# Two routing operations between half products on VectorE, the routing weights used two steps sooner, and the shared expert's tiles split without VectorE

## What was changed

VectorE takes two routing operations in each step from step 1 on, until they are used up, where it took one in most steps. The transposes of the routing weights come in step 12 and not 13, the first routed tiles are weighed in step 13 and not 15, and the catch-up begins there. The two shared tiles are no longer copied by VectorE: ScalarE takes their high part straight from the product, GpSimd their whole low part (from when the routing weights are ready), and their down products come in step 13. The low part of the last tile is VectorE's alone. In the last four down products the two matmuls that need only the high part no longer wait for the low part. ScalarE makes the high part of the second sequence's x before it keeps a copy of x2, and half product 11 stands ahead of the second logits.

```diff
--- before.py
+++ after.py
@@ -44,14 +44,15 @@
 AFTER = 1
 SPLIT = 12
 NF = 3
-ROUTED = 15
-LATE = 15
+ROUTED = 13
+SHARED, SHARED_DOWN = 2, 13
+LATE = 13
 X2T_AT = 4
 HIGH, LOW, DOWN = 1, 2, 4
 NA = ROUTED + 1
 NT = 5
-TWICE = (3, 9, 10)
 HS = 208
+ENDING = 4
 NH = 5
 LOWS = (3, 1, 1, 6, 1, 4)
 EPS = 1e-5
@@ -271,10 +272,15 @@
 
         def weighed(p):
 
-
-            return max(p + AFTER, ROUTED + p * CATCH_UP[0] // CATCH_UP[1])
-
-        STEPS = range(weighed(NC - 1) + DOWN + 1)
+            if p < SC:
+                return SHARED + p
+            return max(p + AFTER, ROUTED + (p - SC) * CATCH_UP[0] // CATCH_UP[1])
+
+        def downed(p):
+
+            return SHARED_DOWN if p < SC else weighed(p) + DOWN
+
+        STEPS = range(downed(NC - 1) + 1)
 
         def due(e, after):
 
@@ -283,7 +289,7 @@
         def splits_at(e):
 
             return [i for i in range(EARLY, NC)
-                    if e == max(i - AHEAD, weighed(i - NW) + DOWN + 1 if i >= NW else 0)]
+                    if e == max(i - AHEAD, downed(i - NW) + 1 if i >= NW else 0)]
 
 
 
@@ -425,16 +431,20 @@
             tree()
 
             def hidden_low(q):
+                if q == 0:
+                    pool.wait_ge(rw_ready, 1)
                 pool.wait_ge(hhi_ready, q + 1)
                 if q >= NH:
                     pool.wait_ge(down_done, q - NH + 1)
-                pool.tensor_tensor(h_lo[q % NH][:, 0:HS], h_t[q % NT][:, 0:HS], h_hi[q % NH][:, 0:HS].bitcast(F32), ALU.subtract).then_inc(lop_ready, 1)
+                h, own = (a_t[q], slice(0, TB)) if q < SC else (h_t[q % NT], slice(0, HS))
+                pool.tensor_tensor(h_lo[q % NH][:, own], h[:, own], h_hi[q % NH][:, own].bitcast(F32), ALU.subtract).then_inc(lop_ready, 1)
 
             for e in STEPS:
                 for i in splits_at(e):
                     low_part(i)
                 for p in due(e, LOW):
-                    hidden_low(p)
+                    if p < NC - 1:
+                        hidden_low(p)
 
         @block.scalar
         def _(act):
@@ -574,8 +584,8 @@
                 if i < 7:
                     high_parts(1)
                 if i == 9:
+                    experts_high(1)
                     keep_x2(1)
-                    experts_high(1)
                 if i == 10:
                     score_sigmoid()
 
@@ -593,10 +603,13 @@
                         act.wait_ge(half_a, HALVES - 1 + f)
                     act.activation(s_t[f % 2], gate_ps[f % NF][:, :], ACT.Silu).then_inc(s_ready, 1)
                 for p in due(e, HIGH):
-                    act.wait_ge(h_ready, p + 1)
+                    if p < SC:
+                        act.wait_ge(half_a, SPLIT + p + 1)
+                    else:
+                        act.wait_ge(h_ready, p - SC + 1)
                     if p >= NH:
                         act.wait_ge(down_done, p - NH + 1)
-                    act.activation(h_hi[p % NH][:, :], h_t[p % NT], ACT.Copy).then_inc(hhi_ready, 1)
+                    act.activation(h_hi[p % NH][:, :], a_t[p] if p < SC else h_t[p % NT], ACT.Copy).then_inc(hhi_ready, 1)
                 if e == X2T_AT + 1:
                     act.wait_ge(x2T_ready, 1)
                     act.activation(x2T, x2_ps[:, :], ACT.Copy).then_inc(x2T_copied, 1)
@@ -848,8 +861,10 @@
                 elif e < NC:
                     dve.wait_ge(up_ready, f + 1)
                     dve.wait_ge(s_ready, f + 1)
-                    if e >= NA:
-                        dve.wait_ge(h_ready, e - NA + 1)
+                    if e >= NA + SC:
+                        dve.wait_ge(h_ready, e - NA - SC + 1)
+                    elif e >= NA:
+                        dve.wait_ge(lop_ready, e - NA + 1)
                     tt(a_t[e % NA], up_ps[f % NF][:, :], s_t[f % 2], ALU.mult).then_inc(a_ready, 1)
 
             def late(e):
@@ -892,28 +907,29 @@
                 dve.wait_ge(hhi_ready, q + 1)
                 if q >= NH:
                     dve.wait_ge(down_done, q - NH + 1)
-                tt(h_lo[q % NH][:, HS:TB], h_t[q % NT][:, HS:TB], h_hi[q % NH][:, HS:TB].bitcast(F32), ALU.subtract).then_inc(lov_ready, 1)
+                own = slice(HS if q < NC - 1 else 0, TB)
+                tt(h_lo[q % NH][:, own], h_t[q % NT][:, own], h_hi[q % NH][:, own].bitcast(F32), ALU.subtract).then_inc(lov_ready, 1)
 
             for e in STEPS:
                 f = e - SPLIT
                 if not late(e):
                     hidden(e)
-                take(routing, (e > 0) + (e in TWICE))
+                take(routing, 2 if e > 0 else 0)
                 for p in due(e, LOW):
-                    hidden_low(p)
+                    if p >= SC:
+                        hidden_low(p)
                 for p in due(e, 0):
+                    if p < SC:
+                        continue
                     if p < SPLIT:
                         dve.wait_ge(half_a, SPLIT + p + 1)
                     else:
                         dve.wait_ge(a_ready, p - SPLIT + 1)
-                    if p >= NT:
+                    if p >= NT + SC:
                         dve.wait_ge(lop_ready, p - NT + 1)
-                        dve.wait_ge(lov_ready, p - NT + 1)
-                    if p < SC:
-                        dve.tensor_copy(h_t[p % NT], a_t[p % NA]).then_inc(h_ready, 1)
-                    else:
-                        dve.wait_ge(rwT_ready, 1)
-                        tt(h_t[p % NT], a_t[p % NA], rw_ps[:, :], ALU.mult).then_inc(h_ready, 1)
+                        dve.wait_ge(lov_ready, p - NT - SC + 1)
+                    dve.wait_ge(rwT_ready, 1)
+                    tt(h_t[p % NT], a_t[p % NA], rw_ps[:, :], ALU.mult).then_inc(h_ready, 1)
                 if late(e):
                     hidden(e)
             dve.wait_ge(down_done, NC)
@@ -1181,9 +1197,8 @@
             out_of(3)
             half_steps(5, 10)
             experts_input(1)
-            half_step(10)
+            half_steps(10, SPLIT)
             logits_of(1)
-            half_step(11)
 
             for e in STEPS:
                 f = e - SPLIT
@@ -1204,17 +1219,30 @@
                     for t in range(BT):
                         ins = pe.transpose(x2_ps[:, t * P:t * P + P], x2[:, t, :], ident)
                     ins.then_inc(x2T_ready, 1)
-                if e == ROUTED - 2:
+                if e == ROUTED - 1:
 
                     pe.wait_ge(rw_ready, 1)
                     pe.wait_ge(x2T_copied, 1)
                     for t in range(BT):
                         ins = pe.transpose(rw_ps[:, t * P:t * P + P], rw[:, t, :, :].rearrange("p r e -> p (r e)"), ident)
                     ins.then_inc(rwT_ready, 1)
-                for p in due(e, DOWN):
-                    pe.wait_ge(lop_ready, p + 1)
-                    pe.wait_ge(lov_ready, p + 1)
-                    three(down_ps[:, :], w_of(2, p), h_hi[p % NH][:, :], h_lo[p % NH][:, :], p == 0, p == NC - 1).then_inc(down_done, 1)
+                for p in [p for p in range(NC) if downed(p) == e]:
+                    wk, hi, lo = w_of(2, p), h_hi[p % NH][:, :], h_lo[p % NH][:, :]
+                    if p >= NC - ENDING:
+                        pe.wait_ge(hhi_ready, p + 1)
+                    else:
+                        pe.wait_ge(lop_ready, p + 1)
+                        if p >= SC:
+                            pe.wait_ge(lov_ready, p - SC + 1)
+                    if p == 0:
+                        pe.wait_ge(half_a, last_half(HALVES, (3,)) + 1)
+                    pe.matmul(down_ps[:, :], wk[0], hi, start=p == 0, stop=False)
+                    pe.matmul(down_ps[:, :], wk[1], hi, start=False, stop=False)
+                    if p >= NC - ENDING:
+                        pe.wait_ge(lov_ready, p - SC + 1)
+                        if p < NC - 1:
+                            pe.wait_ge(lop_ready, p + 1)
+                    pe.matmul(down_ps[:, :], wk[0], lo, start=False, stop=p == NC - 1).then_inc(down_done, 1)
 
 
 # ---- launch: the sequences are shared out, two to a core; the parameters go to each ----
```

## What the kernel has to compute

```python
# x: [16, 256, 128]; a bidirectional Mamba2 layer, then a mixture of experts
x = x + mamba_both_ways(layernorm(x))
h = layernorm(x)                                   # 512 tokens x 128 on a core
scores = sigmoid(h @ gate_w.T)                     # 64 experts in 8 groups
choice = scores + gate_bias
grp = sum of the top 2 of each group of choice     # keep the best 4 groups
idx = top 8 of choice within those groups
rw[t, idx] = 2.5 * scores[t, idx] / sum(scores[t, idx])
routed = sum_e rw[t, e] * ((silu(h @ Wg[e].T) * (h @ Wu[e].T)) @ Wd[e].T)
shared = (silu(h @ Sg.T) * (h @ Su.T)) @ Sd.T
x = x + routed + shared
```

## Baseline

| what | value |
|---|---|
| median of 3 runs (lowest to highest) | 142.7 us (142.48 to 142.87) |
| the profiled execution | 142.68 us, span 140.9 us |
| busy: PE, DVE, ACT, POOL | 95%, 84%, 68%, 68% |
| PE busy, 60 to 130 us | 70.0 of 70 us |
| start to start of two 512-column matmuls when nothing waits | 0.226 us |
| PE waits for DVE line 748 (two times) | 0.7 us |
| PE waits for the low part of x (line 757), ahead of the logits | 0.6 us |
| granted TensorE clock, mean | 0.998 |

### Its profile

The page is one execution under the profiler, slowest core; times in us unless marked ns, Lnnn a source line. Parts: engine busy times, 40 slices in busy tenths (PEclk is TensorE's granted clock), DMA queues, the critical chain, the costliest instruction groups (busy, mean ns, idle before and its releaser), DMA issues.

```text
span 140.9 us, 2592 instructions; the slowest of 8 cores (139.1 to 140.9 us)
## 1 busy us (share of the span) xinstructions
PE 133.5 (95%) x715; PEld 109.8 (78%) x715; DVE 118.1 (84%) x275; ACT 96.4 (68%) x201; POOL 95.9 (68%) x139
## 2 busy tenths in 40 slices
PE   5989999999999899899999999999999999999990
PEld 4656777888998799588878888888888888888850
DVE  2673699779668359969999999999999999999962
ACT  0449894286576965577988885977797689766520
POOL 4449465747696870087669999879878978784340
PEclk9999999999999999999999999999999999999999
DMA  4876703400743430006105425233213000000002
GB/s 86 172 224 157 308 15 110 110 3 19 194 126 112 125 103 0 0 10 189 27 0 137 117 88 149 74 112 111 62 58 112 0 0 0 0 2 5 2 2 74
DMA packets 5633, 11.26 MB, mean 80 GB/s; under 512 B 882, under 2 KB 2418, under 8 KB 5618
## 3 DMA queue, kind: packets, MB, share of 16 engines
q1 hardware_dynamic: 4768, 10.04, 25.5%
q10 hardware_dynamic: 850, 1.05, 2.5%
HBM read 10.82 MB, written 0.26 MB: 79 GB/s over the span
## 4 chain that ended last, share of the span: by engine, by line
PE 72%; DVE 13%; issue 4%; POOL 4%; ACT 3%; POOLq 1%; DVEq 0%; ACTq 0%
PE bank L966 17%; PE bank L968 16%; PE bank L967 16%; PE bank L931 4%; PE bank L977 4%; PE bank L978 4%; DVE arena L748 3%; POOL arena L421 2%; DVE arena L916 2%; PE bank L1071 2%; DVE arena L853 1%; POOL h_lo L431 1%; PE bank L1062 1%; PE bank L1007 1%; ACT L556 1%
## 5 line engine op out<-in xcount | busy, mean ns | idle before, releaser
L369 POOL TENSOR_TENSOR w_lo<-w_stage,w_hi 128x384 fp32r<-128x384 f32 x46 | 47.4, 1042 | 23.5 <-ACT w_hi L463 22.5
L966 PE MATMUL bank<-x_hi,w_hi 128*128 128x512 f32 (+1 forms) x116 | 41.3, 356 | 0.7 <-DVE arena L748 0.7
L968 PE MATMUL bank<-x_lo,w_hi 128*128 128x512 f32 (+1 forms) x116 | 40.1, 345 | 0.0
L967 PE MATMUL bank<-x_hi,w_lo 128*128 128x512 f32 (+1 forms) x116 | 40.0, 345 | 0.0
L599 ACT ACTIVATE h_hi<-arena 128x512 fp32r<-128x512 f32 x46 | 28.6, 633 | 13.7 <-DVE arena L916 11.0
L431 POOL TENSOR_TENSOR h_lo<-arena,h_hi 128x208 fp32r<-128x208 f32 x46 | 31.4, 693 | 7.3 <-ACT h_hi L599 7.1
L916 DVE TENSOR_TENSOR arena<-arena,bank 128x512 f32<-128x512 f32 x44 | 28.7, 675 | 0.0
L895 DVE TENSOR_TENSOR h_lo<-arena,h_hi 128x304 fp32r<-128x304 f32 x46 | 28.2, 637 | 0.3 <-ACT h_hi L599 0.3
L966 PEld LDWEIGHTS bank<-x_hi,w_hi 128*128 128x128 f32 x116 | 21.9, 189 | 4.7 <-issue 1.6
L853 DVE TENSOR_TENSOR arena<-bank,arena 128x512 f32<-128x512 f32 x34 | 23.1, 679 | 1.4 <-PE bank L968 1.4
L968 PEld LDWEIGHTS bank<-x_lo,w_hi 128*128 128x128 f32 x116 | 21.9, 189 | 2.7
(11 more groups left out here) (149 smaller groups left out, 163.8 us busy)
## 6 DMA issues: line engine op xcount, KB each, us to landing
w_stage<-in_wall SPq DMA_DIRECT2D x23, 384.0 KB, 3.8
arena<-in_wc SPq DMA_DIRECT2D x2, 192.0 KB, 6.6
arena<-in_wc ACTq DMA_DIRECT2D x1, 384.0 KB, 8.2
arena<-in_wc ACTq DMA_DIRECT2D x1, 256.0 KB, 7.2
arena<-in_x SPq DMA_DIRECT2D x1, 128.0 KB, 3.3
arena<-in_x ACTq DMA_DIRECT2D x1, 128.0 KB, 3.6
arena<-in_wc ACTq DMA_DIRECT2D x1, 128.0 KB, 6.0
arena<-in_mo SPq DMA_DIRECT2D x2, 64.0 KB, 6.0
```

The source lines that it names most:

```text
L369: pool.tensor_tensor(w_lo[:, at], staged(i), w_hi[:, at].bitcast(F32), ALU.subtract).then_inc(wlo_ready, 1)
L966: pe.matmul(o, wk[0], hi, start=first, stop=False)
L967: pe.matmul(o, wk[1], hi, start=False, stop=False)
L968: return pe.matmul(o, wk[0], lo, start=False, stop=final)
```

## A guess before measuring

TensorE was taken to bound the kernel; a start 1.5 us later, less 0.9 us of tail stalls and 0.2 us of other stalls, gave +0.4 us: 143.0 us, range 142.2 to 143.8.

## Timing with the edit

Change in run time: +1.3%.

| | before | after |
|---|---|---|
| median of 7 runs (lowest to highest) | 142.49 us (142.22 to 142.87) | 144.42 us (143.29 to 145.43) |
| ratio, 95% interval | | 1.0133 (1.0089 to 1.0178) |
| spans of the 8 cores, profiled execution | 139.1 to 140.9 us | 140.5 to 143.7 us |
| longest wait of PE for DVE's half products | 0.4 us | 2.8 us |

The account below looks back on a forecast made before the run.

Parts of the forecast that it names:

- the direction: Whole kernel: slower by over 0.3% had chance 0.40, within 0.3% 0.38, faster by over 0.3% 0.22.
- the rest of the change: Outside the later start: 0.88 us of tail stalls and some 0.2 us of stalls near 61 to 73 us go.
- the later start: First full tile waits for half 19, moving from 57.84 to about 59.9 us; step 14 comes 1.5 us later.
- The step that failed: TensorE from step 12 on: matmuls start 0.226 us apart, work fixed; only the stretch's beginning and tail stalls move the time.
- 0.6 us of waiting ahead of the logits: Gap before the logits, filled by the change: its 0.6 us is absorbed by the wait for half 19.
- VectorE's chain: VectorE before half 19: about 1.6 us of routing plus 0.4 us for dependent pairs, moving it from 57.29 to about 59.3.
- The tail: Last nine matmul starts, 134.45 to 137.37 us: 0.88 us of stalls on the last low parts go.
- The sum without the clock: Whole kernel: 1.5 us lost at the start, minus 0.9 in the tail and 0.2 of other stalls, +0.4 us.

## Afterwards

### Why the direction was right and the time wrong

- **The main cause.** The kernel became 1.33% slower because TensorE stood still for 2.8 us ahead of the first full tile, waiting for VectorE's half product 19, and the granted clock fell to half on some cores of every run. With that wait filled by 11 matmuls of no use, and nothing else different, the clock stayed up on all cores and the ratio was 1.0039 instead of 1.0133. With the old pace of the routing and all else of the change kept, it was 0.9960. Against 142.34 us: the rest of the change gains 0.6 us, the later start costs 1.1 us (1.0039 - 0.9960), the clock 1.3 us (1.0133 - 1.0039), together 1.9 us before rounding.
- **The step that failed.** The prediction held that after the wait TensorE's matmuls start 0.226 us apart, so that its work from there is fixed and the time moves only by when it begins and by the stalls in its tail. Its own terms made a gap of about 3 us (a wait of 0.37 us before, a start 2.1 us later, and 0.6 us of waiting ahead of the logits that moved into it), and it priced this as lost time alone; that the matmuls behind it could be slower was put at nothing, without a reason. In fact matmuls behind the gap started 0.43 us apart on the worst cores: 6.07 us from the first full tile to the first down product where an unharmed core took 3.29. So it forecast +0.4 us and a 40% chance of slower by over 0.3%; the time went up by 1.9 us, out of its range of 142.2 to 143.8.
- **VectorE's chain was right.** The prediction moved half product 19 by 2.0 us, as five routing operations now come first and dependent ones follow each other: from half product 13 to 19 VectorE took 6.17 us before and 8.28 us after, so 2.1 more.
- **The tail was right.** The prediction expected 0.88 us of stalls on the last low parts to go; the last nine starts of matmuls went from 2.92 to 2.05 us on a core with a full clock.
- **The sum without the clock was nearly right, in part because two misses cancel.** +0.4 us was forecast; with the wait filled the kernel took 0.6 us more than the one before, interval 0.2 to 0.9. The later start was put at 1.5 us; with the new pace alone in the kernel before, the cores whose clock stayed up took 1.8 us more (mean span 141.86 against 140.03 us). By the difference the rest of the change gained some 1.3 us beside the new pace, an estimate, where 1.1 was forecast; with the old pace it gained only 0.6, and there TensorE still had waits of 0.8 and 0.9 us near the first full tile, against 0.4 and 0.3 before. The direction was no luck, though the prediction gave it a chance of 40% only: the kernel is slower even with the clock kept up.
- **The two levels of the clock.** The Trainium skill, in TensorE: Matmul & The Clock Gate, section "Part 1: The HAM clock gate", says that a gate ahead of the array is set by how busy TensorE has lately been, and that it passes either the full 2.4 GHz or half of it. The trace agrees: the granted clock of the stretches around the wait is 0.50 or 1.00, and a mixture where it changes within one. The same section says that the number of slow matmuls at the start of a kernel differs between runs of one kernel. Here the spread is seen in the middle of a kernel: the same 2.76 us wait left core 0 untouched and slowed core 2 in one execution.

### What to carry to other kernels

Before moving work ahead on a helper engine, look for what TensorE waits for behind it, and price the gap twice: its length, and the slow matmuls behind it if the clock falls. In this kernel gaps of 0.8 and 0.9 us with a full tile of work between them left the clock alone, gaps of 2.5 and 2.8 us lowered it on about half of the cores, and with eight cores and the slowest as the metric a chance per core becomes a loss in most runs: in all 7 runs of the changed kernel, and in 3 of 4 with the new pace alone. The rest of a change can be sound: here it gained 0.4% once the pace was put back.

### What the runs showed that was not expected

- The loss from one and the same wait is drawn anew for each core and run: 0, about 1.0 us (mean clock 0.987) or 2.9 us (0.976) beyond the mean of 140.8 us. All eight cores of the profiled execution waited the same 2.76 us; what decides which of them loses its clock stays open.
- The clock can fall after work has begun again, and in the profiled execution of the changed kernel the loss was then the smaller one: core 1 (clock 0.987) began again at 58.84 us, its clock fell near 59.4 and was back near 62.8; on core 2 (0.976) it fell at 58.8, during the wait, and was back only at 65.6. With the new pace alone, core 0 had a clock of 1.00 from 58 to 60 us with matmuls from 59.19 us on, and 0.54 from 60 to 62.
- Matmuls on zeros into a free bank kept the clock at its upper level, and made the changed kernel 1.3 us faster, by the ratios, while adding 2.7 us of work to TensorE.
